# Linear attention stage of a two-block network: energies as four fp32 products of 32 rows, chunk sums in one group

## The edit

The energies are four plain fp32 products on the 32 rows of each head group, with their operands on different partitions (kr and q_heads, rows 32g to 32g+32) and results in four banks. q_heads holds q four times, each copy scaled by a 0/1 column that leaves one head of each four. The high and low parts, the spread products, the stacks, their copies and the placing DMAs are gone, and so is the fill with zeros of the old q_heads and spread. GpSimd does the sine products as well as the cosine ones. The sums of k times v are computed in one group per sample and masked once, and the products with them run for all later chunks ahead of the values. The masks of a chunk stand together in VectorE's list, the keys are transposed in ps_p0, ps_y shares the bank of ps_t, and on and oT have buffers of their own.

```diff
...
-        self.q_heads = m.sb("q_heads", [P, 2, G0, J0, N], F32R)
         self.w_in, self.x_in = m.sem("w_in"), m.sem("x_in")
-        self.W_IN = 12 * 16
...
 
     def load(self, eng, a):
...
-        kr = m.sb("kr", [P, N])
-        hi = {n: m.sb("hi_" + n, [P, N], F32R) for n in "qk"}
-        lo = {n: m.sb("lo_" + n, [P, N], F32R) for n in "qk"}
-        q_stack = m.sb("q_stack", [P, G0, N], F32R)
-        k_stack = m.sb("k_stack", [P, 2, G0, N], F32R)
+        kr = [m.sb(f"kr{p}", [P, N]) for p in (0, 1)]
+        q_heads = m.sb("q_heads", [P, 2, J0, N])
...
-        MASKED = G0 + 2
+        MASKED = 2 * G0
...
-        state = m.sb("state", [P, D])
+        state = m.sb("state", [P, 2, T - 1, D])
...
-        on, oT, wo_g = xn, gated, m.sb("wo_g", [P, D])
-        ps_t, ps_e, ps_o, ps_s, ps_y = m.ps("ps_t"), [m.ps("ps_e0"), m.ps("ps_e1")], m.ps("ps_o"), m.ps("ps_s"), m.ps("ps_y")
+        on, oT, wo_g = m.sb("on", [P, T, D]), m.sb("oT", [P, N]), m.sb("wo_g", [P, D])
+        ps_e, ps_o, ps_t = [m.ps(f"ps_e{g}") for g in range(G0)], m.ps("ps_o"), m.ps("ps_t")
+        ps_y = ps_t
         ps_p = [m.ps("ps_p0"), m.ps("ps_p1")]
...
-        USES = (6 + 2 * G0) // 2
-        Q, Q_ROT, K, K_ROT, V, GATE, QS, KS = 0, 1, 2, 3, 4, 5, 6, 6 + G0
-        PLACED = J0 * 16
+        USES = 4
+        Q, Q_ROT, K, K_ROT, V, GATE, KT, SUMS = range(2 * USES)
...
-                    for j in range(J0):
-                        rows = slice(32 * j, 32 * j + 32)
...
-                    for g in range(G0):
-                        eng.wait_ge(emptied[(QS + g) % 2], nth(QS + g, s))
-                        if g == 0 and before is not None:
-                            eng.wait_ge(energy_done, before * 16 + 16)
-                        place(s, p, g)
-
...
-                def times_cosine(s, i):
+                def turn_by_position(s, i):
                     name = "qk"[i]
                     eng.wait_ge(emptied[0], nth(2 * i, s))
                     eng.tensor_tensor(act[name][:, :], act[name][:, :], cos[:, :], ALU.mult).then_inc(cos_done, 1)
-
-                def low(s, p, i):
-                    name = "qk"[i]
-                    eng.wait_ge(hi_done, 2 * s + i + 1)
-                    rot = (qr[p], kr)[i]
-                    eng.tensor_tensor(lo[name][:, :], rot[:, :], hi[name][:, :].bitcast(F32), ALU.subtract).then_inc(lo_done, 1)
+                    eng.wait_ge(emptied[1], nth(2 * i + 1, s))
+                    eng.tensor_tensor(act[name + "_rot"][:, :], act[name + "_rot"][:, :], sin[:, :], ALU.mult).then_inc(sin_done, 1)
 
...
+                def gate_output(s):
                     eng.wait_ge(y_done, s)
                     eng.tensor_tensor(wo_g[:, :], wo[:, :], k.gates[:, s, 0, :], ALU.mult).then_inc(wo_g_done, 1)
...
+                def step(s, front, late, ahead, p):
+                    if late is not None:
+                        gate_output(late)
+                    if front is not None:
+                        turn_by_position(front, 0)
+                    if late is not None:
+                        late_rstd(late)
+                    if front is not None:
+                        turn_by_position(front, 1)
                     if ahead is not None:
                         norm_rstd(ahead)
+                    if front is not None:
+                        place_values(front, 1 - p)
...
-                def turn(s):
+                def turn(s, late):
                     eng.wait_ge(xn_done, s + 1)
-                    eng.wait_ge(k_tok_done, s)
+                    if late is not None:
+                        eng.wait_ge(x_done, late)
...
-                def spread_parts(s, i):
-
-                    name, first = (("q", QS), ("k", KS))[i]
-                    eng.wait_ge(lo_done, 2 * s + i + 1)
+                def turn_k(s, p):
+                    eng.wait_ge(rot_done, 2 * s + 2)
+                    eng.wait_ge(emptied[0], nth(KT, s) - 1)
+                    for t in range(T):
+                        last = eng.transpose(ps_p[0][:, t * P:(t + 1) * P], kr[p][:, t * P:(t + 1) * P], k.ident[:, :])
+                    last.then_inc(filled[0], 1)
+
+                def sums(s, p):
+
+                    eng.wait_ge(k_tok_done, s + 1)
+                    eng.wait_ge(emptied[1], nth(SUMS, s) - 1)
+                    for c in range(T - 1):
+                        last = eng.matmul(ps_p[1][:, c * D:(c + 1) * D], k_tok[:, p, c, :], v_tok[:, p, c, :], start=True, stop=True)
+                    last.then_inc(filled[1], 1)
+
+                def energy(s, p, c):
+
+
+                    if c == 0:
+                        eng.wait_ge(rot_done, 2 * s + 2)
+                        eng.wait_ge(q_heads_done, s + 1)
+                    eng.wait_ge(masked_done, s * 16 + 4 * c)
                     for g in range(G0):
-                        n = first + g
-                        eng.wait_ge(emptied[n % 2], s * USES + n // 2)
-                        eng.matmul(ps_p[n % 2][:, :], spread[:, 2 * i, g, :], hi[name][:, :], start=True, stop=False)
-                        eng.matmul(ps_p[n % 2][:, :], spread[:, 2 * i + 1, g, :], lo[name][:, :],
-                                   start=False, stop=True).then_inc(filled[n % 2], 1)
-
-                def turn_k(s):
-                    for t in range(T):
-                        last = eng.transpose(ps_t[:, t * P:(t + 1) * P], kr[:, t * P:(t + 1) * P], k.ident[:, :])
-                    last.then_inc(kT_turned, 1)
-
-                def energy(s, p, n):
...
-                def sums(s, p, c):
-
-                    if c == 0:
...
+                        rows = slice(32 * g, 32 * g + 32)
+                        eng.matmul(ps_e[g][:, :], kr[p][rows, c * P:(c + 1) * P], q_heads[rows, p, :, c * P:(c + 1) * P],
+                                   start=True, stop=True).then_inc(energy_done, 1)
+
+                def carried(s, p):
+
+
+                    eng.wait_ge(emptied[1], nth(SUMS, s))
+                    eng.wait_ge(gated_done, s)
+                    for c in range(T - 1):
+                        out = slice((c + 1) * P, N)
+                        eng.matmul(ps_o[:, out], state[:, p, c, :], qr[p][:, out], start=(c == 0), stop=False, skip_group_check=True)
 
...
                     if c == 0:
-                        eng.wait_ge(gated_done, s)
                         eng.wait_ge(v_heads_done, s + 1)
                     eng.wait_ge(masked_done, s * 16 + 4 * c + 4)
...
-                                              masked[:, (4 * c + g) % MASKED, j * P:(j + 1) * P], start=(c == 0 and j == 0),
+                                              masked[:, (4 * c + g) % MASKED, j * P:(j + 1) * P], start=False,
...
+                def turn_gated(s, front):
 
                     eng.wait_ge(gated_done, s + 1)
                     eng.wait_ge(x_done, s)
+                    if front is not None:
+                        eng.wait_ge(hT_done, front + 1)
...
                 def step(s, front, late, ahead, p):
-
                     energy(s, p, 0)
-                    energy(s, p, 1)
-                    sums(s, p, 0)
                     if front is not None:
-                        turn(front)
-                    if late is not None:
-                        turn_gated(late)
-                    energy(s, p, 2)
-                    energy(s, p, 3)
+                        turn(front, late)
+                    carried(s, p)
                     if front is not None:
                         project(front, Q)
                         project(front, Q_ROT)
-                    energy(s, p, 4)
-                    energy(s, p, 5)
+                    if late is not None:
+                        turn_gated(late, front)
+                    energy(s, p, 1)
                     values(s, p, 0)
-                    sums(s, p, 1)
                     if front is not None:
                         project(front, K)
                         project(front, K_ROT)
-                    energy(s, p, 6)
-                    energy(s, p, 7)
-                    if late is not None:
-                        turn_normed(late)
+                    energy(s, p, 2)
+                    values(s, p, 1)
                     if front is not None:
                         project(front, V)
                         project(front, GATE)
-                    energy(s, p, 8)
-                    energy(s, p, 9)
-                    values(s, p, 1)
-                    sums(s, p, 2)
+                    if late is not None:
+                        turn_normed(late)
+                    energy(s, p, 3)
+                    values(s, p, 2)
                     if late is not None:
                         product_out(late)
-                    energy(s, p, 10)
-                    energy(s, p, 11)
                     if front is not None:
-                        spread_parts(front, 0)
-                    energy(s, p, 12)
-                    energy(s, p, 13)
```

(152 more changed lines are left out.)

89 lines of the change are left out of this document (12 added, 77 removed).

## What the kernel has to compute

```python
# L0_attn_x: (8, 512, 128); 16 heads of 8
def attn(x, Wq, Wk, Wv, Wo, Wg1, Wg2, ln_w, ln_b):
    q, k, v = silu(x @ Wq), silu(x @ Wk), x @ Wv      # split into heads
    q, k = rope(q), rope(k)
    energy = einsum('bhnd,bhmd->bhnm', q, k) * tril   # no softmax
    out = einsum('bhnm,bhmd->bhnd', energy, v)        # heads joined
    out = layernorm(out * sigmoid(x @ Wg1 @ Wg2)) * ln_w + ln_b
    return out @ Wo
...
h = layernorm(x) * (1 + ca) + sa
x = x + ga * attn(h, ...)      # the stage that is changed
# then: mixture of experts, latent attention, feed-forward (unchanged)
```

## Where the time went without the edit

| | |
|---|---|
| median of 3 runs | 935.6 us |
| profiled execution, time / span | 936.28 us / 934.4 us |
| mean granted TensorE clock | 0.93 |
| PE, DVE busy | 86%, 66% |
| ACT, POOL busy | 49%, 48% |

### One profiled run, no edit

One profiled execution on the slowest core, in us unless ns is written; L12 is line 12 of the kernel. 1 busy time (PEld: TensorE's weight loads), 2 busy tenths in 40 slices (PEclk: granted clock), 3 DMA queues, 4 the chain that ended last, 5 costly groups with the idle time before them and its releaser, 6 DMA issues. The chain is left out here.

```text
span 934.4 us, 15172 instructions
## 1 busy us (share of the span) xinstructions
PE 799.5 (86%) x4856; PEld 532.9 (57%) x4856; DVE 619.3 (66%) x1403; ACT 454.8 (49%) x830; POOL 449.0 (48%) x454
## 2 busy tenths in 40 slices
PE   4598888998669988796879899999999999886786
PEld 3355555666458866695445465656565656433676
DVE  2657566776548576583476787878787777706674
ACT  2434444444124365430237475757575757543653
POOL 5634223332124143453008485848484858584343
PEclk9889899999859999997689999999999999987799
DMA  6311111111010000200000000000000000000011
GB/s 201 99 29 39 29 46 45 45 46 46 2 51 1 4 12 1 62 1 26 0 1 1 1 1 2 1 2 0 1 0 1 1 2 1 1 1 1 1 35 58
DMA packets 24664, 20.95 MB, mean 22 GB/s; under 512 B 6338, under 2 KB 19377, under 8 KB 24474
## 3 DMA queue, kind: packets, MB, share of 16 engines
q1 hardware_dynamic: 24218, 20.04, 8.0%
q0 software_dynamic: 384, 0.13, 0.1%
HBM read 9.53 MB, written 2.11 MB: 12 GB/s over the span
## 5 line engine op out<-in xcount | busy, mean ns | idle before, releaser
L1923 DVE TENSOR_REDUCE a_top<-a_ps_m 128x1 f32<-128x512 f32 x256 | 167.0, 667 | 60.7 <-PE a_ps_m L1702 60.1
L1841 ACT ACTIVATE a_expo<-a_ps_s 128x512 f32<-128x512 f32 x256 | 148.7, 604 | 79.7 <-PE a_ps_s L1712 75.4
L1653 POOL TENSOR_TENSOR a_expo_sum<-a_expo_sum,a_expo 128x512 f32<-128x512 f32 x112 | 146.6, 1309 | 19.6 <-ACT a_expo L1841 8.4
L1702 PE MATMUL a_ps_m<-a_key_hi,a_q_hi 128*128 128x512 f32 x256 | 108.9, 429 | 13.1 <-DVE a_top L1923 9.9
L661 DVE TENSOR_TENSOR masked<-ps_e,causal 128x512 f32<-128x512 f32 x128 | 86.1, 684 | 44.3 <-PE ps_e L415 44.1
L1711 PE MATMUL a_ps_s<-a_q_both,a_key_hi 128*128 128x512 f32 x256 | 111.3, 435 | 3.1 <-ACT a_expo L1841 2.7
L1653 POOL TENSOR_TENSOR a_expo_sum<-a_expo 128x512 f32<-128x512 f32 x56 | 71.9, 1284 | 67.3 <-ACT a_expo L1841 67.2
L1712 PE MATMUL a_ps_s<-a_q_hi,a_key_lo 128*128 128x512 f32 x256 | 102.2, 399 | 0.0
L415 PE MATMUL ps_e<-q_heads,k_stack 128*128 128x512 f32 x128 | 62.7, 550 | 25.0 <-DMA q_heads<-q_stack 23.5
L1892 DVE RECIPROCAL a_inverse<-a_total 128x64 f32<-128x64 f32 x128 | 66.5, 533 | 22.9 <-ACT a_total L1830 22.9
L1711 PEld LDWEIGHTS a_ps_s<-a_q_both,a_key_hi 128*128 128x128 f32 x256 | 48.7, 190 | 57.1 <-ACT a_expo L1841 41.8
(11 more groups left out here) (350 smaller groups left out, 1752.1 us busy)
## 6 DMA issues: line engine op xcount, KB each, us to landing
q_heads<-q_stack SPq DMA_DIRECT2D x128, 64.0 KB, 2.0
x<-in_L_attn_x_dram SPq DMA_DIRECT2D x8, 256.0 KB, 2.8
gates<-gate_scratch SPq DMA_DIRECT2D x1, 2048.0 KB, 7.3
out_dram<-x SPq DMA_DIRECT2D x8, 256.0 KB, 2.3
wmod<-in_L_wmod_dram SPq DMA_DIRECT2D x2, 384.0 KB, 3.5
f_wo<-in_L_attn_W_O_dram SPq DMA_DIRECT2D x1, 512.0 KB
z_w<-in_L_ffn_w_dram SPq DMA_DIRECT2D x2, 256.0 KB
cos<-in_cos_dram SPq DMA_DIRECT2D x1, 256.0 KB
```

Source lines behind the costliest of these rows:

```text
L1653: eng.tensor_tensor(expo_sum[:, h % RING, :], expo[:, h % RING, 0, :] if t == 1 else expo_sum[:, h % RING, :], expo[:, h % RING, t, :], AL ...
L1702: eng.matmul(ps_m[n % 2][:, :], q_hi[:, p, h, t * P:(t + 1) * P], key_hi[:, p, :], start=True, stop=True).then_inc(rough, 1)
L1841: eng.activation(expo[:, h % RING, t, :], ps_s[n % 2][:, :], ACT.Exp, scale=SCALE).then_inc(expo_done, 1)
L1923: eng.tensor_reduce(top[:, n:n + 1], ps_m[n % 2][:, :], AX.X, ALU.max).then_inc(top_done, 1)
```

## Measured

New time over old: 0.942, so faster.

The changed kernel takes 883.28 us (median of 4 runs, 879.74 to 885.03) against 936.05 us for the kernel before in the same comparison; the ratio is 0.942, 95% interval 0.936 to 0.948. The profiled execution took 885.03 us, its span is 882.7 us, the mean granted clock 0.924.

What follows compares the result with a forecast made beforehand. The prediction took a chain between engines to bound the kernel, with VectorE the floor afterwards; first energy -8, step 0 -12 and six steps -28 sum to -48 us, from 936 to 888 us, range 868 to 914.

Steps and rivals of the forecast that it cites:

- Row groups overlap as column groups do, four energies in 1.1 to 1.4 us: TensorE's energies: fp32 products in different row groups overlap, so four take about 1.1 to 1.4 us instead of 14 to 16 for sixteen in series.
- the rival that the prediction named: TensorE's energies: row groups do not overlap in fp32, 3.5 to 4 us a chunk, step about 29 us; slower given 0.05.
- If they do not overlap, six steps lose 3 us each and the last energies 6, and the total ends near 945: Whole stage without row-group overlap: TensorE becomes the floor, total near 945 us if little prologue gain remains; slower given 0.05.
- the prologue's gain: Before step 1: first energy near 31.5 instead of 39.9 us (-8), and step 0 22 instead of 33.6 us (-12).
- The chain between engines bounds the step, the placing DMAs first: Steady step of 26.6 us: TensorE, in order, waits for ScalarE's stack copies, placing DMAs and masks that free two banks.
- VectorE is the floor with 18 us and about 4 us of hand-overs, 22 us a step: Steady step after the change: VectorE's work about 18 us, masks 10.9 of it, plus about 4 for order and hand-overs.
- the late statistics behind TensorE's projections: Steady step: a hand-over named, with gated output behind the last values, within the about 4 us added to VectorE's 18.
- the six steps were forecast at -28 us: Six steady steps: each saves 4.6 us, going from 26.6 to 22 us, -28 in all.
- Step 0 takes 33.6 us before and 22 after: Step 0: about 33.6 us, from step 1 starting near 73.5, falls to 22 us, a gain of 12 us.
- the earlier first energy: Prologue: the first energy comes near 31.5 instead of 39.9 us, a gain of 8 us.

## Looking back

### Why the prediction was right

The prediction was 888 us with a range of 868 to 914; the kernel took 883.28 us, and 936.05 before. The main cause of the 53 us is that TensorE, which works through its list in order, lost both work and waits: the products that fed the block-diagonal operand, the waits for the DMAs that placed it, and the waits for masks that would have come in their place. In the six steady steps before it was busy for 142.5 us and waited 13.8 us for placing DMAs, 159.3 us in all; after, it was busy for 115.5 us and waited 7.5 us, 123.0 us in all. Two parts of the change were measured. (1) The chain that made the block-diagonal operand (high and low parts, spread products, stack copies, placing DMAs, zero fill) cost about 36 us: the kernel before without it took 905.71 us against 941.79 in that comparison, ratio 0.963. (2) The regrouping, that is four banks, the masks of a chunk together and the sums of k times v at once, with the other small moves of the change, gave most of the rest: from the kernel without the chain to the changed kernel with the old form of energy (one fp32r pass over all rows, which mixes four head groups, so that only its time counts) the time fell from 905.71 to 877.91 us and the steady step from 24.0 to 20.3 us.

The two shares hold in this order only, for each part hides some of the other. With only the DMAs gone TensorE was busy for 138.4 of 141.7 us, and every step took 23.6 us. With the rest of the chain gone too it was busy for 121.5 us, yet the six steps took 140.3: it waited 17.9 us for masks, behind VectorE's statistics and normalising of the sample ahead, and the granted clock fell to 0.90 to 0.96 in five steps of 23.7 to 24.2 us. In the sixth, where VectorE has no sample ahead, it stayed at 1.00 and the step took 20.5 us, as long as with the regrouping (20.1 to 20.3 us). So the spread products did cost about 3 us a step, and the regrouping is what let the other five steps have them.

- "Row groups overlap as column groups do, four energies in 1.1 to 1.4 us": right. Eight passes of 512 columns and 32 rows stood in 1.14 us; over all 128 rows they held TensorE for 3.43 us, a step rose from 20.5 to 28.5 us, and the kernel took 940.33 us, the same as the kernel before. So the overlap is what makes fp32 energies affordable, and the rival that the prediction named was the right one to fear. It is not what gained the time: with one fp32r pass over full rows the kernel was 877.91 us. The Trainium skill, page "TensorE: Matmul & The Clock Gate", section "Measured speedup vs the span model", gives 3.07 times for four products of 32 rows and 512 columns; the traces here agree, with 3.2 times (3.43 us over 1.07).
- "If they do not overlap, six steps lose 3 us each and the last energies 6, and the total ends near 945": near the 940.33 us measured, but the sum does not add up. 936 and 24 are 960, and 945 needs 15 of the 20 us of the prologue's gain to remain, where "little" was said. By the traces 10.5 us of it remained, six steps lost 11.4 and not 18, and what follows them lost 4.
- "The chain between engines bounds the step, the placing DMAs first": right as far as it went. Without the DMAs alone the kernel took 915.12 us and a step 23.6 instead of 26.5 us. But behind the DMAs lay no further chain: TensorE by itself filled the step. The prediction priced the removed work in one lump and gave the regrouping no price of its own. In the prologue step 1 began at 56.7 us with the whole chain gone, instead of 66.8; 6.8 of these 10 us come before the first energy, and with the zero fill gone VectorE's normalising in step 0 took 2.37 instead of 9.24 us.
- "VectorE is the floor with 18 us and about 4 us of hand-overs, 22 us a step": mis-sized, 20.5 us measured, and the floor is not VectorE's. In a step of 20.54 us VectorE was busy for 17.29 and idle for 3.25, TensorE busy for 19.33. With 1.4 us of products put back on VectorE a step grew by 0.5 us only. VectorE's largest wait is the one that was named, the late statistics behind TensorE's projections (9.8 us in six steps). With the step at 22 the six steps were forecast at -28 us; they gave -36.3.
- "Step 0 takes 33.6 us before and 22 after": the 33.6 was a guess by going back three periods of 26.6 us. The steps before are not equal: 25.9, 29.2, 27.9, 26.6, 24.9 and 24.8 us. Step 1 began at 70.33, not 73.5, so step 0 was 30.5 us; it became 21.3. This term gave -9.1 instead of -12, and the earlier first energy -6.9 instead of -8.
- Not foreseen: the last step and the end of the stage gave another -3.4 us, and the later stages, whose code is the same, took +4.0 us at a granted clock of 0.91 instead of 0.93. The errors cancel in part, which is luck: -48 forecast, -51.7 in the spans.

The unequal steps come mostly from the clock. These are the windows of the six steady steps of the kernel before (busy us of each engine, granted clock, DMA share, GB/s):

```profile
70.30:96.20 25.90, 22.89 (x218) 15.54 (x214) 18.38 (x46) 12.50 (x23) 9.50 (x13) 1.00 0.18 42
96.20:125.40 29.20, 25.60 (x219) 16.71 (x215) 18.20 (x46) 12.51 (x23) 9.48 (x13) 0.88 0.17 40
125.40:153.30 27.90, 24.55 (x218) 16.09 (x214) 18.16 (x46) 12.52 (x23) 9.49 (x13) 0.94 0.16 37
153.30:179.90 26.60, 24.20 (x218) 16.18 (x214) 18.17 (x46) 12.51 (x23) 9.48 (x13) 0.94 0.17 40
179.90:204.80 24.90, 22.68 (x219) 15.45 (x215) 18.34 (x46) 12.52 (x23) 9.50 (x13) 1.00 0.19 44
204.80:229.60 24.80, 22.51 (x218) 15.41 (x214) 16.16 (x34) 12.50 (x23) 8.23 (x11) 1.00 0.18 43
```

The three steps at 1.00 take 25.2 us on average, the other three 27.9, together 8.1 us more: TensorE was busy for 6.3 us more with the same list, and waited 1.8 us more for placing DMAs. In the fourth step TensorE waited 1.87 us for a placing DMA, and a little later its passes took twice as long (1.83 us for two that elsewhere take 1.02), the lower of the two levels, 1.2 instead of 2.4 GHz:

```profile
157.24 0.49 PE L415 MATMUL ps_e<-q_heads,k_stack 128*128 128x512 f32 x1 [1.87 <-DMA q_heads<-q_stack]
...
158.43 1.83 PE L389 MATMUL ps_p<-hT,wq_rot 128*128 128x512 f32 x2
```

In the run without the DMAs (its energies are all zero) and in the changed kernel the granted clock was 1.00 in all steady steps. It is not a matter of DMAs: without the whole chain there were none, and it fell in five steps behind waits for masks. Nor does a wait always bring a fall: the first and the last two steps before waited 1.95, 1.77 and 1.76 us and kept the full clock. What decides between them stays open.

Open also: which part of the regrouping gives how much. The sine products on GpSimd gave about 0.5 us of the 3.7 us a step. The running sum has a wait of its own in the kernel before, 3.9 us in six steps. Banks and masks could not be parted from it: with two banks in the changed kernel the fp32 products lose their overlap, a chunk's energies take 3.56 instead of 1.07 us, and the kernel took 973.5 to 979.6 us. The Trainium skill, page "TensorEngine Tiling (Array Packing)", section "Gotcha 1: PSUM Pressure", says that row tiles write to different PSUM banks and can't use one bank at the same time; no run here shows it, as with two banks the kernel's own semaphores kept the two pairs apart.

### What to carry to other kernels

Before pricing a removed chain as one sum, ask at each of its links what wait comes next. Here the wait for the DMAs stood before a TensorE that was busy for 97% of the step, and when its products were taken out as well, waits for masks took their place: only a step without that VectorE work showed what they had cost (20.5 instead of 23.6 us). Products with few rows in different row groups made full fp32 nearly as cheap as a single fp32r pass (883.28 against 877.91 us), when they were issued back to back into as many banks as there are groups. Take a period from several steps and look at the granted clock of each before extrapolating from one, in an experiment as well: four equal steps of 24.0 us at a clock of 0.90 to 0.96 looked like a floor and were not one.

### What the runs showed of the hardware

Four fp32 products of 32 rows and 512 columns in four row groups take 1.14 us together, and two of them take 1.13: half the work saved nothing. In each of the six steady steps VectorE's rotation of q with two SBUF operands and one of GpSimd's products began within 0.05 us of each other, and one of the two took longer: in three steps VectorE's took 1.79 or 1.80 us and GpSimd's 1.28 or 1.29, in the other three VectorE's took 0.68 and GpSimd's 1.79 to 1.86. In the prologue of the kernel before, four normalising operations on VectorE, 1.11 us elsewhere, took 9.24 us while GpSimd filled q_heads with zeros (the first line is VectorE's, the second GpSimd's fill); with that fill taken out together with the rest of the chain they took 2.37 us, beside a fill of v_heads of 1.80 us.

```profile
33.31 9.24 DVE L637 TENSOR_SCALAR xn<-x,moments,rstd 128x128 f32<-128x128 f32 x4 [3.38 <-POOL rstd L312]
...
34.97 6.92 POOL L105 MEMSET q_heads<- 128x8192 f32 x1
```
